# A four-layer graph network on one core: two scatter streams, the first attention regrouped over the engines, and products laid between the norms

## Chip, cores and metric

One Trainium2 chip (trn2), one of its cores. The metric is the device time of one execution in microseconds, as the median of several runs.

## What is computed

1250 nodes with 512 features, 21,250 edges sorted by target, an attribute of 8 heads per edge. Four layers follow each other, each behind a layer norm and ReLU:

```python
def _exphormer_attn(x, edge_index, Wq, Wk, Wv):
    score = jnp.einsum('ehd,ehd->eh', K[src], Q[dst]) * scale
    score = jnp.exp(jnp.clip(score, -5.0, 5.0))[..., None]
    wV = jax.ops.segment_sum(V[src] * score, dst, num_segments=N)
    Z = jax.ops.segment_sum(score, dst, num_segments=N)
    return (wV / (Z + 1e-06)).reshape(N, D)
```

Layer 0 is this attention, a residual and a batch norm; layer 1 is two SAGE convolutions (mean of the neighbours by one weight, the node by another); layer 2 a GCN convolution, batch norm and GELU; layer 3 an attention with a softmax over the edges of a node and a bias per edge. Everything is float32.

## The kernel before, in words

The five engines each run one program; they meet at semaphores alone. TensorE's order is the order of the stages in the block at the end: `ln0`, `qkv0`, `count`, `attend0`, `bn0`, `sage1`, `z1`, `sage2`, `x2`, `gcn`, `qkv3`, `attend3`. Nodes stand in 10 blocks (`NB`) of 125 (`B`), and 1250 columns in three chunks of 417, 417 and 416 (`CHUNKS`).

**Edges.** `counts` holds how many edges join each pair of nodes, dense. The edge attributes go into a dense table in HBM: `zero_table` fills it, and `scatter` (line 645, instruction at 654) adds 170 tiles of 125 rows with indirect DMAs from GpSimd, each waiting for the one before to land. 90 of them (`EARLY_SCATTERS`) are issued in `count_gpsimd`, 80 in `sage1_gpsimd` behind the additions of b2 (line 1164). The weights of a row of nodes are read back by `load_weights` (line 1414).

**First attention** (`attend0_*`, lines 886 to 1065). There are 12 groups (four pairs of heads by three chunks), each of 10 steps, one per block of source nodes. A step of TensorE is `scores` (two products of 64 rows, line 894) and `weighted` (line 908); per two steps there is one `denominators` (four products of 32 columns, line 922). Scores are issued one pair of steps ahead. ScalarE takes the exponential out of PSUM (line 999), VectorE clamps it (1047) and multiplies it with the counts (1053). Once a group, the denominators of the group before are stored, turned into columns (`columns`), inverted, widened, turned back (`spread`) and stored, and `normalise` divides by them. Probabilities lie in a ring of 7 buffers.

**Norms.** `norm_and_turn` (line 167) serves all four. Per block, VectorE adds (`arrive`) and takes statistics, ScalarE takes a root, normalises (201) and stores the turned block (206), and TensorE makes the block (`produce`) and turns it (`turn`, line 226) `ahead` blocks later. PSUM has 8 banks: four for `produce`, four for `turn`.

**Gathers.** `gather` (line 449) multiplies node features with `counts` in bfloat16: 12 units in three groups of four, each over three parts of the features (upper, middle, last), 10 blocks each, so 40 products a pass (line 469). `split` makes the parts on VectorE (442 and 446). Behind the third gather, line 1348 stores.

**The rest.** `z1_vector` (line 1228) makes the masks of the last attention (1234) once the b2 additions are done, and `z1_sync` saves them; `sage2_vector` waits for the saves before it splits. `x2` makes x2 (line 1291) within the second norm, then `xw` (line 400, stores at 1299 and 1300 in turn on ScalarE and VectorE). `qkv3` runs the third norm, then k3, v3 and q3, whose stores wait until x is saved; the saves are queued on SyncE behind `load_weights(0)`, and that behind the last scatter. `attend3_sync` (line 1526) loads weights and mask of row i+2, then stores row i-1 and loads the row of x that `add_out` (line 1742) adds. The transposes of the last attention are line 1589, its first VectorE instruction line 1698.

The lines that order the scatters and the masks:

```python
pool.wait_ge(s_scat, 16 * t)              # scatter, t >= 1
dve.wait_ge(s_b2add, NB)                  # z1_vector
sp.wait_ge(s_scat, 16 * TILES)            # qkv3_sync, before load_weights(0)
```

## Time and profile before

| | us |
|---|---|
| median of 3 runs (lowest to highest) | 1427.82 (1424.94 to 1428.49) |
| the profiled execution | 1423.87 |
| its span, first to last instruction | 1422.0 |

The profile is of one execution. An instruction group's row gives its busy time and the mean of one instruction, then the idle time of its engine before it and what ended that. A float32 product leaves two records, so 80 records are 40 products; a timeline merges neighbours of one line, so its starts are at times better read than its durations. The end of a matmul is modelled.

### The profile page before, as it was taken

What the parts mean: (1) busy time and instruction counts of PE and PEld (TensorE: products, weight loads), DVE (VectorE), ACT (ScalarE), POOL (GpSimd) and SP (SyncE); (2) the same over time, 40 slices, a digit from 0 to 9 for tenths busy, and PEclk for the clock granted to TensorE, in tenths of its full rate; (3) what the DMA queues carried; (4) which work ended last, traced back from release to release, by engine and by line L of the source; (5) the groups of instructions that cost most, each with busy time, mean ns of one, the idle gap of its engine ahead of it and who ended that gap; (6) DMA issues with size and microseconds to landing.
All of it is one profiled execution on the core that took longest, in us unless ns stands there. A gap on an engine that the chain in (4) does not pass through costs nothing. (4 is left out here: it accounts for less than half of the span.)

```text
span 1422.0 us, 19818 instructions
## 1 busy us (share of the span) xinstructions
PE 1306.8 (92%) x8064; PEld 732.4 (52%) x8064; DVE 851.2 (60%) x1417; ACT 518.2 (36%) x882; POOL 536.5 (38%) x244
## 2 busy tenths in 40 slices
PE   5999979999999679998999999959998999999998
PEld 3656753332323255554444444545445777767775
DVE  6898867878787794003412243371117878888885
ACT  5117863434344340011001211161015656665664
POOL 0000000455555455563455553545204444444443
PEclk9999999999999979999999999979999999999999
DMA  7579999211100311102211113111708687787740
GB/s 209 193 236 328 328 333 323 41 3 2 2 3 2 87 14 2 3 2 89 61 3 2 2 2 105 3 3 2 189 33 203 135 183 170 178 183 175 176 106 23
DMA packets 103925, 147.07 MB, mean 103 GB/s; under 512 B 72985, under 2 KB 73615, under 8 KB 101297
## 3 DMA queue, kind: packets, MB, share of 16 engines
q1 hardware_dynamic: 32911, 144.35, 36.9%
q0 software_dynamic: 70720, 1.06, 5.0%
q8 instruction: 71, 1.16, 0.3%
q10 hardware_dynamic: 195, 0.27, 0.1%
q14 instruction: 28, 0.22, 0.1%
HBM read 86.24 MB, written 59.05 MB: 102 GB/s over the span
## 5 line engine op out<-in xcount | busy, mean ns | idle before, releaser
L654 POOL DMA_INDIRECT edge_weights<-mem x170 | 362.4, 2132 | 616.9 <-DMA edge_weights<-mem 616.7
L400 PE MATMUL ps<-mem 128*128 128x417 f32 (+2 forms) x816 | 319.5, 551 | 7.8 <-ACT mem L1437 2.6
L1562 POOL TENSOR_TENSOR mem<-mem 125x1250 f32<-125x1250 f32 x40 | 148.7, 3718 | 253.0 <-ACT mem L1654 253.0
L400 PEld LDWEIGHTS ps<-mem 128*128 128x128 f32 (+1 forms) x816 | 157.1, 194 | 156.7 <-issue 150.3
L469 PE MATMUL ps<-mem 125*128 125x417 bf16 (+1 forms) x1080 | 206.5, 353 | 7.0 <-ACT mem L206 2.1
L469 PEld LDWEIGHTS ps<-mem 125*128 125x128 bf16 x1080 | 105.8, 98 | 107.7 <-issue 12.8
L1654 ACT ACTIVATE mem<-mem 125x1250 f32<-125x1250 f32 x80 | 108.2, 1353 | 127.9 <-DVE mem L1698 127.8
L1698 DVE CUSTOM_DVE_ANT_0 mem<-ps,mem 125x1251 f32<-125x1251 f32 x80 | 113.6, 1458 | 40.8 <-PE ps L1574 33.6
L999 ACT ACTIVATE mem<-ps 125x834 f32<-125x834 f32 (+1 forms) x120 | 98.4, 862 | 100.5 <-PE ps L894 100.5
L1053 DVE TENSOR_TENSOR mem<-mem 125x834 f32<-125x834 f32 (+1 forms) x120 | 123.3, 1028 | 4.1
L894 PE MATMUL ps<-mem 64*125 64x417 f32 (+1 forms) x480 | 104.2, 546 | 11.4 <-issue 6.8
L908 PE MATMUL ps<-mem 125*64 125x417 f32 (+1 forms) x480 | 100.3, 529 | 13.3 <-DVE mem L1053 13.1
L1662 ACT ACTIVATE mem<-ps 125x500 f32<-125x500 f32 (+1 forms) x240 | 108.2, 530 | 7.9 <-PE ps L1589 5.4
L1589 PE MATMUL ps<-mem 125*125 125x125 f32 x800 | 101.7, 282 | 8.7 <-DVE mem L1698 8.2
L1574 PE MATMUL ps<-mem 64*125 64x417 f32 x480 | 99.9, 535 | 2.9 <-DVE mem L1698 2.1
L1589 PEld LDWEIGHTS ps<-mem 125*125 125x125 f32 x800 | 93.0, 192 | 17.5 <-issue 17.3
L1047 DVE TENSOR_SCALAR mem<-mem 125x834 f32<-125x834 f32 (+1 forms) x120 | 76.6, 638 | 36.8 <-ACT mem L999 36.7
L1604 PEld LDWEIGHTS ps<-mem 125*64 125x64 f32 x1600 | 85.3, 136 | 23.7 <-issue 23.7
L1710 DVE SCALAR_TENSOR_TENSOR mem<-mem 125x1250 f32<-125x1250 f32 x40 | 97.1, 2427 | 0.1
L1604 PE MATMUL ps<-mem 125*64 125x125 f32 x1600 | 94.7, 272 | 0.0
L1574 PEld LDWEIGHTS ps<-mem 64*125 64x125 f32 x480 | 48.1, 186 | 50.7 <-issue 29.2
L894 PEld LDWEIGHTS ps<-mem 64*125 64x125 f32 x480 | 40.3, 185 | 62.8 <-issue 49.7
(161 smaller groups left out, 1295.8 us busy)
## 6 DMA issues: line engine op xcount, KB each, us to landing
edge_weights<-mem SPq DMA_DIRECT2D x12, 4072.0 KB, 44.2
mem<-edge_weights SPq DMA_DIRECT2D x10, 4375.0 KB
mem<-edge_keys_row SPq DMA_DIRECT2D x10, 1062.5 KB, 5.6
mem<-edge_weights SPq DMA_DIRECT2D x10, 507.8 KB
mem<-in_x SPq DMA_DIRECT2D x10, 448.0 KB
edge_masks<-mem SPq DMA_DIRECT2D x10, 305.2 KB
mem<-edge_masks SPq DMA_DIRECT2D x10, 273.4 KB
edge_weights<-mem POOLq DMA_INDIRECT x170, 3.6
```

The source lines that it names most:

```text
L400: last = nc.tensor.matmul(bank(u)[:, 0:right.shape[-1]], left, right, start=(j == 0), stop=(j == len(pairs) - 1))
L469: last = nc.tensor.matmul(ps[:, u % 8, 0:cn], left, cpart(counts[:, i, c0:c0 + cn]), start=(n == 0 and i == 0), stop=(n == len(passes) - 1 ...
L654: pool.indirect_dma_start(table, bass.IndirectOffsetOnAxis(ap=widx[:, t:t + 1], axis=0), wsum[:, t, :], None, compute_op=ALU.add).then_inc ...
L894: last = nc.tensor.matmul(ps[0:B, 2 * (it % 2) + hh, 0:cn], kT[half, pr, i * B:(i + 1) * B], aT[half, pr, c0:c0 + cn], start=True, stop=True)
L1053: nc.vector.tensor_tensor(p, p, many_heads, ALU.mult).then_inc(s_mask, 1)
L1562: nc.gpsimd.tensor_tensor(p, p, weights[i % 2][:, :, 2 * pr + 1], ALU.mult).then_inc(s_wp, 1)
L1574: last = nc.tensor.matmul(ps[0:B, 3 * hh + c, 0:WIDE], qT[half, pr, i * B:(i + 1) * B], kflat[half, pr * N + c * WIDE:pr * N + (c + 1) * W ...
L1589: last = nc.tensor.transpose(ps[0:B, 3 * hh + g, j * B:(j + 1) * B], pslot[(2 * s + hh) % 4][:, (j0 + j) * B:(j0 + j + 1) * B], ident[0:B, ...
L1604: last = nc.tensor.matmul(ps[64 * hh:64 * hh + 64, 6, pr * B:(pr + 1) * B], vn[:, j, h * DH:(h + 1) * DH], turnedp[s % 2][hh][:, j, :], st ...
L1654: nc.scalar.activation(pslot[n % 4][:, 0:N], pslot[n % 4][:, 0:N], ACT.Exp, bias=mx[:, n % 4:n % 4 + 1], scale=-1.0).then_inc(s_e3, 1)
L1662: nc.scalar.activation(turnedp[s % 2][hh][:, j0:j0 + nj, :], turned_bank(hh, g), ACT.Copy).then_inc(s_tps, 1)
L1698: nc.vector.tensor_tensor_reduce(pslot[n % 4].rearrange("p (a b) -> p a b", a=3), ps[0:B, 3 * hh:3 * hh + 3, 0:WIDE], masks[i % 2].rearran ...
```

## The change

- Scatters: all 170 are issued in `count_gpsimd`, in turn from two halves of the tiles, each half with a semaphore of its own. Only where edges fall outside the bands do the two wait for each other. The additions of b2 follow them.
- First attention: ScalarE makes relu(score x scale + 5) out of PSUM and then exp(that - 5) in place; VectorE takes the minimum with exp(5) and multiplies by the counts in one instruction, and adds masked blocks into two buffers (six additions a group, `ADDS`). TensorE's denominators read these sums, twice a group. Scores are issued two pairs ahead; ScalarE's small steps per group move.
- Norms: `norm_and_turn` takes work to lay between: the first pass of the first gather beside the turns of the first norm, xw behind those of the second (stored by VectorE alone, source and remainder buffers swapped), v3 behind those of the third. `produce` and `turn` have two banks each there.
- The masks are made in two buffers of their own, with no wait for the additions of b2.
- The additions to the diagonal of `counts` stand before the second norm, not behind it.
- In the last attention the mask is loaded before the weights, and the row of the output and of x go before both.

The diff, cut to its core:

```diff
-            def vector(dve):
+            def vector(dve, follow=None):
...
+                    if follow and i >= ahead + 3:
+                        follow(dve, i - ahead - 3)
                 inverse(NB - 1, 0)
                 inverse(NB - 1, 1)
+                if follow:
+                    for i in range(NB - ahead - 3, NB):
+                        follow(dve, i)
...
-                for i in range(NB + ahead):
+                for i in range(NB + ahead + 2):
                     if i < NB and produce:
                         produce(pe, i)
-                    if i >= ahead:
+                    if ahead <= i < NB + ahead:
                         turn(i - ahead)
+                        if beside:
+                            beside(pe, i - ahead)
+                    if follow and i >= ahead + 2:
+                        pe.wait_ge(stored, past + i - ahead - 1)
+                        follow(pe, i - ahead - 2)
...
+            def block_of_first_pass(pe, i):
+                for u in groups[0]:
+                    m, c0, cn = MC[u]
+                    nc.tensor.matmul(ps[:, u % 8, 0:cn], upper(source[:, i, m * 128:(m + 1) * 128]),
+                                     upper(counts[:, i, c0:c0 + cn]), start=(i == 0), stop=False)
+
+            def pe_(pe, many, packed=None, begun=False):
                 def run(count_parts):
                     for g, group in enumerate(groups):
                         passes = [(part, cpart) for part in range(3) for cpart in count_parts]
                         for n, (part, cpart) in enumerate(passes):
+                            if begun and g == 0 and n == 0:
+                                continue
...
+        s_scat = [sem(f"weights_scattered{j}") for j in range(2)]
+        STREAM = TILES // 2
+
+        def scatter(pool, in_bands):
+
+            for n in range(TILES):
+                k, stream = divmod(n, 2)
+                t = stream * STREAM + k
+                if k:
+                    pool.wait_ge(s_scat[stream], 16 * k)
+                if not in_bands and n:
+                    pool.wait_ge(s_scat[1 - stream], 16 * (k + stream))
                 pool.indirect_dma_start(table, bass.IndirectOffsetOnAxis(ap=widx[:, t:t + 1], axis=0), wsum[:, t, :],
-                                        None, compute_op=ALU.add).then_inc(s_scat, 16)
+                                        None, compute_op=ALU.add).then_inc(s_scat[stream], 16)
...
-        EARLY_SCATTERS = 90
-
         def count_gpsimd(pool):
+            pool.wait_ge(s_outside, 5)
+            found = pool.value_load(outside)
+            pool.wait_ge(s_fill, 16 * FILL_DMAS)
+            pool.wait_ge(s_wsum, BATCHES)
+            pool.wait_ge(e0, 4)
+            with pool.If(found < 1):
+                scatter(pool, True)
+            with pool.Else():
+                scatter(pool, False)
...
+        ADDS = ((2, 0, (0, 2)), (3, 1, (1, 3)), (4, 0, (4,)), (7, 0, (5, 7)), (8, 1, (6, 8)), (9, 0, (9,)))
...
-                    pe.wait_ge(s_exp0, it - 1)
+                    pe.wait_ge(s_low, it - 1)
...
-            def denominators(it):
-
-                g, pr, c, i = steps0[it]
-                cn = CHUNKS[c][1]
-                if i == 1 and g == 0:
+            def denominators(g, half):
+
+                cn = CHUNKS[groups0[g][1]][1]
+                pe.wait_ge(s_acc, len(ADDS) * g + 3 + 3 * half)
+                if g == 0:
                     pe.wait_ge(s_cev, NB - 1)
-                if i == 1 and g >= 2:
+                if half == 0 and g >= 2:
                     pe.wait_ge(s_zb, g - 1)
                 for n in range(4):
-                    hh, odd = divmod(n, 2)
+                    hh, which = divmod(n, 2)
                     last = nc.tensor.matmul(ps[32 * n:32 * n + 32, 6 + g % 2, 0:cn], ones[0:B, 0:32],
-                                            probs[(it - 1 + odd) % RING][:, hh * cn:(hh + 1) * cn],
-                                            start=(i == 1), stop=(i == NB - 1))
+                                            added[which][:, hh * cn:(hh + 1) * cn], start=(half == 0), stop=(half == 1))
                 last.then_inc(s_den, 1)
...
-            scores(0)
-            scores(1)
+            for it in range(4):
+                scores(it)
             pe.wait_ge(s_cev, 4)
             degrees(0, False)
             for it, (g, pr, c, i) in enumerate(steps0):
                 if i % 2 == 0:
                     continue
+                for n in (it + 3, it + 4):
                     if n < len(steps0):
                         scores(n)
+                if g >= 1 and i == 1:
+                    denominators(g - 1, 1)
                 weighted(it - 1)
                 weighted(it)
-                denominators(it)
+                if i == 5:
+                    denominators(g, 0)
...
+            denominators(len(groups0) - 1, 1)
...
+            def exps(it):
+                cn = CHUNKS[steps0[it][2]][1]
+                p = probs[it % RING][:, 0:2 * cn]
+                act.wait_ge(s_low, it + 1)
+                nc.scalar.activation(p, p, ACT.Exp, bias=negated_bound[0:B, :]).then_inc(s_exp0, 1)
+
+            def ramp(it):
+                cn = CHUNKS[steps0[it][2]][1]
                 act.wait_ge(s_sc, it + 1)
                 if it >= RING:
                     act.wait_ge(s_pv, it - RING + 1)
-                    act.wait_ge(s_den, (it - RING) // 2 + 1)
+                    act.wait_ge(s_acc, sums_reading(it - RING))
                 nc.scalar.activation(probs[it % RING][:, 0:2 * cn].rearrange("p (a b) -> p a b", a=2),
+                                     ps[0:B, 2 * (it % 2):2 * (it % 2) + 2, 0:cn], ACT.Relu, bias=bound[0:B, :],
+                                     scale=SCALE).then_inc(s_low, 1)
+
+            for it, (g, pr, c, i) in enumerate(steps0):
+                if i % 2 == 0:
+                    continue
+                ramp(it - 1)
+                ramp(it)
+                exps(it - 1)
+                exps(it)
+                if g == 0 and i in (3, 5, 7):
+                    store_degrees(act, (3, 5, 7).index(i), False)
+                if g >= 2 and i == 1:
+                    store_spread(g - 2)
+                if g >= 1 and i == 5:
                     store_denominators(g - 1)
-                if g >= 1 and i == 5:
+                if g >= 1 and i == 9:
                     widen(g - 1)
-                if g >= 1 and i == 8:
-                    store_spread(g - 1)
+            store_spread(len(groups0) - 2)
...
+            def add_masked(it):
+
+                g, i = divmod(it, NB)
+                cn = CHUNKS[groups0[g][1]][1]
+                for n, (at, which, terms) in enumerate(ADDS):
+                    if at != i:
+                        continue
+                    left, right = ((it - i + j) % RING for j in (terms[0], terms[-1]))
+                    into = added[which][:, 0:2 * cn]
+                    dve.wait_ge(s_mask, it + 1)
+                    if g == 0 and n == 0:
+                        dve.wait_ge(s_cev, NB)
+                    if len(terms) == 1:
+                        dve.wait_ge(s_acc, len(ADDS) * g + n)
+                    elif which == 0 and (g or n):
+                        dve.wait_ge(s_den, 2 * g + (n > 2))
+                    nc.vector.tensor_tensor(into, into if len(terms) == 1 else probs[left][:, 0:2 * cn], probs[right][:, 0:2 * cn],
+                                            ALU.add).then_inc(s_acc, 1)
+
             for it, (g, pr, c, i) in enumerate(steps0):
                 c0, cn = CHUNKS[c]
                 p = probs[it % RING][:, 0:2 * cn]
                 dve.wait_ge(s_exp0, it + 1)
-                nc.vector.tensor_scalar(p, p, LO, HI, ALU.max, ALU.min).then_inc(s_clip, 1)
-                dve.wait_ge(s_clip, it + 1)
-                p = p.rearrange("p (a b) -> p a b", a=2)
                 if g < 3 and i == 0:
                     dve.wait_ge(s_cev, (4, 7, NB)[c])
+                p = p.rearrange("p (a b) -> p a b", a=2)
                 many_heads = counts[:, i, c0:c0 + cn].rearrange("p (a b) -> p a b", a=1).to_broadcast([B, 2, cn])
-                nc.vector.tensor_tensor(p, p, many_heads, ALU.mult).then_inc(s_mask, 1)
...
-                if g >= 1 and i == 4:
+                if g >= 1 and i == 5:
                     invert(g - 1)
-                if g >= 1 and i == 8 and g + 1 < len(groups0):
+                if g >= 1 and i == 9 and g + 1 < len(groups0):
                     normalise(g - 1)
+            add_masked(len(steps0) - 1)
...
-            "ln1", xn, hn, add_bank(s_x1p, s_x1, xn, xld, reloaded=True), turned_block(aT)(s_x1p, s_x1))
+            "ln1", xn, hn, add_bank(s_x1p, s_x1, xn, xld, reloaded=True, banks=2, first=4),
+            turned_block(aT, banks=2, first=4)(s_x1p, s_x1), turn_banks=(6, 2))
...
-            scatter(pool, EARLY_SCATTERS, TILES)
...
-            ln1_pe(pe)
+            ln1_pe(pe, beside=g1[4])
             pe.wait_ge(s_x1, NB)
             pe.wait_ge(*h1_turned)
             found = pe.value_load(many[0:1, :], min_val=0, max_val=EDGES)
-            g1[0](pe, found, s_pack)
+            g1[0](pe, found, s_pack, begun=True)
...
-            dve.wait_ge(s_b2add, NB)
...
-            "ln2", xn, hn, add_bank(s_x2p, s_x2, xn, xn), produce_x2, ahead=2)
+            "ln2", xn, hn, add_bank(s_x2p, s_x2, xn, xn, banks=2), produce_x2, ahead=2, turn_banks=(2, 2))
...
-            ln2_pe(pe)
-            pe.wait_ge(s_w2, 16)
-            pe.wait_ge(s_x2, NB)
-            pe.wait_ge(*h2_turned)
-            xw[0](pe)
+            ln2_pe(pe, lambda pe, j: xw[0](pe, only=j))
...
-            ln2_v(dve)
...
+            ln2_v(dve, lambda dve, j: xw[2](dve, only=j))
+            dve.wait_ge(xw[3]["d"], NB)
             for u in range(NB):
                 sp3[0](dve, u)
+            dve.wait_ge(*h2_turned)
+            for u in range(NB):
                 sp3[1](dve, u)
...
-            ln3_pe(pe)
-            for q in s_w3:
-                pe.wait_ge(q, 16)
+            pe.wait_ge(s_w3[2], 16)
+            ln3_pe(pe, lambda pe, j: v3[0](pe, only=j))
+            pe.wait_ge(s_w3[1], 16)
             pe.wait_ge(s_x3, NB)
             pe.wait_ge(*h3_turned)
             k3[0](pe)
-            v3[0](pe)
+            pe.wait_ge(s_w3[0], 16)
...
-            ln3_v(dve)
+            dve.wait_ge(s_b3, 32)
+            ln3_v(dve, lambda dve, j: v3[2](dve, only=j))
             k3[2](dve)
-            dve.wait_ge(s_b3, 32)
-            v3[2](dve)
...
+            load_mask(sp, 1)
             load_weights(sp, 1)
-            load_mask(sp, 1)
             for i in range(NB):
-                if i + 2 < NB:
-                    sp.wait_ge(s_wt, PAIRS * (i + 1))
-                    sp.wait_ge(s_wp, PAIRS * (i + 1))
-                    load_weights(sp, i + 2)
-                    load_mask(sp, i + 2)
                 if i >= 1:
                     sp.wait_ge(s_ob, i)
                     sp.dma_start(out[(i - 1) * B:i * B, :], xb).then_inc(s_out, 16)
                     sp.wait_ge(s_out, 16 * i)
                     sp.dma_start(xb, xsave[i * B:(i + 1) * B, :]).then_inc(s_xb, 16)
+                if i + 2 < NB:
+                    sp.wait_ge(s_wt, PAIRS * (i + 1))
+                    sp.wait_ge(s_wp, PAIRS * (i + 1))
+                    load_mask(sp, i + 2)
+                    load_weights(sp, i + 2)
```

## Rows read from the trace of the kernel before

**Rows 1.** The page, part 1: busy us, share of the span, instructions.
```profile
PE 1306.8 (92%) x8064; PEld 732.4 (52%) x8064; DVE 851.2 (60%) x1417; ACT 518.2 (36%) x882; POOL 536.5 (38%) x244
```

**Rows 2.** Timeline of TensorE, first attention: start, duration, line, operation, records.
```profile
256.83 1.66 PE L894 MATMUL ps<-mem 64*125 64x416 f32 x8
...
259.97 0.91 PE L922 MATMUL ps<-mem 125*32 125x416 f32 x8
...
264.78 0.69 PE L932 MATMUL ps<-mem 128*105 128x128 f32 x4
...
273.87 0.97 PE L894 MATMUL ps<-mem 64*125 64x417 f32 x4
...
389.99 0.97 PE L894 MATMUL ps<-mem 64*125 64x416 f32 x4
```

**Rows 3.** Groups by line and form: busy us, mean ns | idle before, releasers.
```profile
L654 POOL DMA_INDIRECT edge_weights<-mem x170 | 362.4, 2132 | 616.9 <-DMA edge_weights<-mem 616.7 <-issue 0.2
...
L1654 ACT ACTIVATE mem<-mem 125x1250 f32<-125x1250 f32 x80 | 108.2, 1353 | 127.9 <-DVE mem L1698 127.8
...
L1710 DVE SCALAR_TENSOR_TENSOR mem<-mem 125x1250 f32<-125x1250 f32 x40 | 97.1, 2427 | 0.1
...
L1053 DVE TENSOR_TENSOR mem<-mem 125x834 f32<-125x834 f32 x80 | 82.3, 1028 | 2.7
...
L999 ACT ACTIVATE mem<-ps 125x834 f32<-125x834 f32 x80 | 66.0, 863 | 68.3 <-PE ps L894 68.3
...
L1047 DVE TENSOR_SCALAR mem<-mem 125x834 f32<-125x834 f32 x80 | 50.4, 630 | 28.6 <-ACT mem L999 28.5
...
L414 ACT ACTIVATE mem<-ps 128x417 f32<-128x417 f32 x16 | 8.3, 518 | 45.5 <-PE ps L400 45.5
...
L1215 ACT ACTIVATE mem<-ps,mem 128x417 f32<-128x417 f32 x8 | 4.9, 608 | 112.4 <-PE ps L400 112.4
...
L372 ACT ACT_TABLE_LOAD x1 | 1.3, 1283 | 0.0
...
L349 DVE SCALAR_TENSOR_TENSOR mem<-mem 85x250 f32<-85x250 f32 x1 | 0.4, 415 | 0.0
```

**Rows 4.** Timeline of ScalarE, first attention.
```profile
308.11 1.62 ACT L999 ACTIVATE mem<-ps 125x834 f32<-125x834 f32 x2 [1.95 <-PE ps L894]
```

**Rows 5.** Timeline of GpSimd: the first scatter.
```profile
250.69 2.14 POOL L654 DMA_INDIRECT edge_weights<-mem  x1 [247.36 <-DMA edge_weights<-mem]
```

**Rows 6.** Timeline of TensorE, from the end of z1 to the third gather.
```profile
668.36 0.70 PE L500 MATMUL ps<-mem 128*125 128x128 f32 x4 [3.86 <-DVE mem L414]
...
670.88 9.92 PE L469 MATMUL ps<-mem 125*128 125x417 bf16 x40 [1.81 <-DVE mem L414]
...
682.12 59.71 PE L469 MATMUL ps<-mem 125*128 125x417 bf16 x320 [1.32 <-DVE mem L442]
...
807.49 7.03 PE L1291 MATMUL ps<-mem 128*125 128x512 f32 x16
...
859.34 67.24 PE L469 MATMUL ps<-mem 125*128 125x417 bf16 x360 [1.77 <-DVE mem L1300]
```

**Rows 7.** Timeline of TensorE: the first gather, behind the first norm.
```profile
520.39 69.64 PE L469 MATMUL ps<-mem 125*128 125x417 bf16 x360 [2.13 <-ACT mem L206]
```

**Rows 8.** Timeline of VectorE, the split behind the first norm.
```profile
515.99 6.10 DVE L442 TENSOR_TENSOR mem<-mem 125x512 f32<-125x512 f32 x10
```

**Rows 9.** Timeline of ScalarE, third norm: the first stored turn.
```profile
945.25 0.57 ACT L206 ACTIVATE mem<-ps 128x500 f32<-128x500 f32 x1
```

**Rows 10.** Timeline of TensorE, k3, v3 and q3.
```profile
956.59 82.33 PE L400 MATMUL ps<-mem 128*128 128x417 f32 x208 [1.34 <-ACT mem L206]
...
1041.52 24.12 PE L400 MATMUL ps<-mem 128*128 128x417 f32 x64 [2.60 <-ACT mem L1437]
```

**Rows 11.** Waits in the last attention: us in total, times, longest.
```profile
DVE mem L1742 <- DMA mem<-x_saved: 19.3, 7, 4.0
...
PE ps L1589 <- DVE mem L1698: 7.4, 6, 3.2
```

142 lines of the change are left out of this document (67 added, 75 removed).

## Prediction

> **What bounds the kernel now.** I read the page first: TensorE is busy 92% of the span, twice as much as ScalarE and half as much again as VectorE [rows 1]. So time leaves only where TensorE gets less work or where it waits. I then read its timeline stage by stage, and the groups by form.
>
> In the first attention TensorE runs a fixed beat. Two steps take 3.98 us: from 256.83 to 264.78 are two beats, and in each the scores and weighted sums take 3.14 (256.83 to 259.97) and one set of denominators 0.84. Twelve groups of five beats follow; five of them go from 273.87 to 389.99, so one takes 23.2 us [rows 2]. Five beats are 19.9; the other 3.3 are `columns`, `spread` and two short waits. ScalarE and VectorE follow behind: per step an exponential of 863 ns, a clamp of 630 and a product of 1028 [rows 3]. Two exponentials back to back take 1.62 [rows 4], so the second begins 0.76 after the first: about 0.1 of each duration is covered by the next.
>
> **First attention.** Removed: denominators fall from five sets a group to two, 36 sets in all, at 0.84 us: 30 us of TensorE. Also the two waits per group, if scores two pairs ahead cover them. TensorE then has 5 x 3.14 + 2 x 0.84 + 1.1 = 18.5 us per group (the 0.69 of `columns` [rows 2], less overlap, and as much again, an estimate, for `spread`).
>
> ScalarE gets a second pass over each step. The ramp reads PSUM with a bias column. Such a bias costs 608 against 518 ns at 417 elements [rows 3], so I take 863 + 90 = 953 ns, 0.85 after overlap. The exponential now reads SBUF with a bias: 1353 ns at 1250 elements, and at 0.83 ns an element ((863 - 518)/417) that is 1006 at 834, 0.90 after overlap. Ten steps: 17.5; three small activations (like the 518 row) add 1.3: 18.8 us per group.
>
> VectorE loses the clamp (120 x 0.63) and gains six sums of 834 elements a group, 72 in all, each like the product, 1028. The product becomes a min-and-multiply of the same inputs: the contiguous scalar-tensor-tensor of 250 elements took 415 [rows 3], and 584 more elements at the product's rate give about 1.02. So 16 x 1.03 less 0.1 of overlap is 14.9, plus inversion and normalising, an estimate of 2.6: 17.5 us.
>
> All three engines come within 1.5 us of each other, ScalarE last. One hand-over is new. `normalise(g-1)` on VectorE stands behind product 9 of group g, but waits for `store_spread(g-1)`, which ScalarE issues only after the first pair of group g+1; queued behind it are that group's products, and TensorE's second denominators wait for the last sum. Following one group: after the last product and its sum VectorE is free 3.5 us behind ScalarE's last exponential, waits 1, normalises until 2.5 after the next pair's exponential, and delivers the last sum 1.9 later. TensorE asks for it at 4.2 on that scale and gets it at 4.4; it makes the loss up before ScalarE needs the next scores. So I add 0.6 for hand-overs: 19.4 us a group. That saves 3.8 x 11 = 42 us; the first group, where degrees fill TensorE, gives 2 and the tail, with one more sum and a later normalise, takes 2 back. **42 us**; bounds: 49 (18.8 a group) and 19 (21.5, ScalarE by whole durations without overlap).
>
> **Scatters.** GpSimd now issues all 170 ahead of the additions of b2, which had 90 ahead of them. Today a scatter is 2.13 us busy, and (616.9 - 247.4)/169 = 2.2 us idle until it has landed [rows 3, 5]; with a second stream that idle time holds the other stream's issue. From 250.7, 170 x 2.13 to 2.5 end between 613 and 676, the additions 13 later. The new x2 stage needs them near 692: a start near 685 (742 less the 57 saved ahead of it, below) and one block of 7.03 [rows 6]. I cost it at nothing; its cover is that margin. The bound above is the rival below. The later stages gain: `load_weights(0)` no longer waits for the scatters, so the saves of x don't queue behind it.
>
> **First norm.** The gather's first pass (40 products) goes between the turns. Its stage afterwards was 360 products in 69.64 us; at the undisturbed rate of 59.71/320 = 0.187 [rows 6, 7] the remaining 320 take 59.7. They need the upper remainders, done at 515.99 + 6.10 = 522.1 [rows 8]. End at 581.9 for 590.0: 8, of which I take **7.5**; not less than 2, if TensorE, now with 1.7 us of work per 1.6 us of norm, is late. The two-bank hand-over instead of four costs nothing: the addition that frees a bank is done within one turn.
>
> **Masks apart.** The mask work no longer waits for the b2 additions, so it lies under z1. Gone are the 3.86 us before the last turn-back, and the excess of the first pass (670.88 to 682.12 for 40 products that need 7.5): 3.7 [rows 6]. **7.5**, at least 4.
>
> **x2 and xw.** After the last x2 block (807.49 + 7.03) until the third gather at 859.34 are 44.8 us, for two turns (1.2), 40 products, 80 records, at the x2 rate of 0.44 per record (35.2) and a wait of 1.8 [rows 6]. Interleaving hides the other 6.6. The splits come after all stores now: 6.1 for the uppers against a first pass of 7.5, so they stay hidden with 1 us of margin. The diagonal additions move ahead of x2's norm, under its first block. **5.7**; 3 to 7.
>
> **Third norm with v3.** v3 can begin once ScalarE has stored turn 0, at 945.8 [rows 9]; between that and k3 at 956.59 lie 10.8 us with eleven sets of transposes, 5.2. The idle 5.6 is filled. The 2.60 before the last q3 products, where stores waited for the saves of x, goes too [rows 10]. **8.2**; 4 to 11.
>
> **Last attention.** The mask load and the row of x go ahead of the weights. VectorE waited 19.3 us for rows of x, but TensorE waited only 7.4 for VectorE [rows 11]. I take **8**, nearest to what TensorE felt; 4 to 12, since the weights themselves now land later, with a row of slack except in row 1.
>
> **Sum:** 42 + 7.5 + 7.5 + 5.7 + 8.2 + 8 = 79. The profiled execution took 1423.87 (span 1422.0), so 1345; it stands 4 below the median of the runs shown, which gives 1427.8 - 79 = 1349.
>
> **Rivals.**
> The second stream does not overlap (slower). If a scatter is only taken up when the one before has landed, each takes 4.3 us, and 170 end near 985 with the additions near 998: VectorE stands at x2's wait for b2 until then, about 306 us behind 692, and TensorE with it: 1655. The point at which it decides: over 2.5 us per scatter x2 begins to wait, at 2.99 the whole gain is gone. Against it: idle time of GpSimd ends with landing alone, and the streams wait on semaphores of their own [rows 3, 5]. The Trainium skill speaks for it: "DMA: Bandwidth & Descriptors", section "SWDGE vs HWDGE vs iDMA", says that only one software queue is allocated; no row here has two scatters in flight. 0.06.
>
> Tables (slower). Exponential and Relu alternate; if each change reloaded a table at the 1.3 us of its own instruction, two loads a pair would give 120 x 1.28 = 154 us over the 60 pairs, on the engine that is last: 1503. The rule of the Trainium skill in "ScalarE: Activation LUTs", section "Table sets: the hidden batching unit", has Relu in every set, and the trace agrees: one load (the row of line 372) serves Exp, Square, Relu and Copy until line 1012 asks for Sqrt [rows 3]. 0.02.
>
> The hand-over dominates: VectorE's normalising delays the last sum so far that ScalarE waits for scores, or activations don't overlap. A group takes 20.5 to 22: 1361 to 1378. For it: three engines within 1.5 us leave no slack. 0.22.
>
> Min-and-multiply is dear. The other scalar-tensor-tensor, of 1250 elements with a strided input, took 2427 [rows 3], 1.94 ns an element; at that price ten take 16.2 and VectorE 24.3 a group, 1.1 above today: 1349 + 54 = 1403. The contiguous row speaks against it. 0.06. That losses eat everything: 0.02.
>
> **How the numbers follow.** Forecast 0.62, and it gives 1349. About 0.3% can be told from no change. Faster by more: 0.62 + 0.22 + 0.06 = 0.90; within: 0.02; slower: 0.08. Summing the best bounds gives 95 us (1333), the worst 36 (1392). The range 1332 to 1388 takes in the hand-over rival and most bounds; outside are dear VectorE, both slower rivals and the corner of the bounds.
>
> **What would show it.** Right: groups of 19 to 20 us in attention 0, ScalarE over 90% busy there, no table load between; scatters 2.0 to 2.3 apart, ending before 680; no wait of x2's addition for GpSimd; the second gather starting under 2 us after the turn-back; xw between x2 products. Wrong: a group over 21, a gap of ScalarE for scores, scatters over 2.5 apart.

## The result, and the profile after

The changed kernel takes 1359.68 us (median of 4 runs, 1356.76 to 1362.88) against 1427.37 in the same job: ratio 0.9528, 95% interval 0.9502 to 0.9555. The profiled execution took 1358.38 with a span of 1356.6. So 68 us went; 79 were forecast, and the time is 11 above the forecast, inside the range. The two profiled executions, from which the stages below are read, differ by 65.

Read stage by stage, from the start of one stage on TensorE to the start of the next, the agreement is much worse than the total says:

| Stage | before, us | after, us | gain | forecast |
|---|---|---|---|---|
| first attention | 293.2 | 245.7 | 47.5 | 42 |
| first norm and gather | 94.1 | 91.8 | 2.3 | 7.5 |
| z1 to second gather's end (masks apart) | 150.4 | 141.6 | 8.8 | 7.5 |
| x2 and xw | 116.7 | 133.7 | **-16.9** | 5.7 |
| third gather to third norm | 75.8 | 75.8 | 0 | 0 |
| third norm, v3, k3, q3 | 131.3 | 121.6 | 9.7 | 8.2 |
| last attention | 355.6 | 341.3 | 14.2 | 8 |

These rows of the page after answer to [rows 1, 3]:

```profile
PE 1259.3 (93%) x7776; PEld 724.0 (53%) x7776; DVE 838.6 (62%) x1374; ACT 626.6 (46%) x997; POOL 553.5 (41%) x246
...
L677 POOL DMA_INDIRECT edge_weights<-mem x170 | 375.8, 2210 | 325.7 <-issue 291.0
...
L1129 DVE SCALAR_TENSOR_TENSOR mem<-mem 125x834 f32<-125x834 f32 (+1 forms) x120 | 118.8, 1015 | 19.5 <-ACT mem L1040 18.7
L1048 ACT ACTIVATE mem<-ps,mem 125x834 f32<-125x834 f32 (+1 forms) x120 | 108.7, 964 | 9.9 <-PE ps L934 9.6
L1040 ACT ACTIVATE mem<-mem 125x834 f32<-125x834 f32 (+1 forms) x120 | 112.8, 1000 | 0.0
```

TensorE has 47.5 us less work, and the three new prices (min-and-multiply 1015 ns, ramp 964, exponential 1000) are those of the forecast (1020, 953, 1006) within 12 ns. The scatters' idle time fell from 616.9 to 325.7 us, of which 244 lie ahead of the first.

The timeline of TensorE after (start, duration, line, records, and in brackets the idle time ahead of the row and who ended it) answers to [rows 2, 6, 7, 10]:

```profile
272.36 0.91 PE L962 MATMUL ps<-mem 125*32 125x416 f32 x8 [0.31 <-DVE mem L1118]
...
291.50 0.91 PE L962 MATMUL ps<-mem 125*32 125x417 f32 x8 [0.53 <-DVE mem L1118]
...
463.12 0.62 PE L234 MATMUL ps<-mem 125*128 125x125 f32 x4 [0.89 <-ACT mem L214]
...
465.56 0.62 PE L234 MATMUL ps<-mem 125*128 125x125 f32 x4 [0.63 <-ACT mem L214]
...
480.96 59.78 PE L492 MATMUL ps<-mem 125*128 125x417 bf16 x320 [1.43 <-DVE mem L457]
...
616.26 67.15 PE L492 MATMUL ps<-mem 125*128 125x417 bf16 x360 [0.91 <-DVE mem L429]
...
720.53 8.99 PE L1372 MATMUL ps<-mem 128*125 128x512 f32 x16 [22.37 <-DVE mem L1226]
...
817.86 67.22 PE L492 MATMUL ps<-mem 125*128 125x417 bf16 x360 [1.62 <-DVE mem L1379]
...
904.55 1.07 PE L234 MATMUL ps<-mem 125*128 125x125 f32 x4 [1.69 <-ACT mem L214]
```

An attention group takes 19.1 us here (272.36 to 291.50; 19.0 on average over nine groups), with a wait of 0.3 to 0.5 for VectorE's last sum. In the first norm the turns of neighbouring blocks are 2.4 us apart (463.12, 465.56), each behind a wait for L214, the store of a turned block. So VectorE's split into upper and remainder parts starts late:

```profile
474.80 6.10 DVE L457 TENSOR_TENSOR mem<-mem 125x512 f32<-125x512 f32 x10
```

That is 23.9 us after the norm's first product (450.86), where it was 17.9 before (515.99 [rows 8], first product at 498.14). The rest of the gather starts when this row ends. The row that matters most in the whole trace is that at 720.53: TensorE stands 22.4 us, because VectorE hasn't added x2's first block (L1226). The timeline of GpSimd shows why:

```profile
289.60 2.77 POOL L677 DMA_INDIRECT edge_weights<-mem  x1 [0.31 <-issue]
292.67 2.50 POOL L677 DMA_INDIRECT edge_weights<-mem  x1 [0.30 <-issue]
...
702.84 1.99 POOL L677 DMA_INDIRECT edge_weights<-mem  x1 [0.31 <-issue]
704.79 12.26 POOL L1247 TENSOR_TENSOR mem<-mem 125x512 f32<-125x512 f32 x10
```

The scatters do overlap, but from the first (247.7) to the last (702.84) they are 2.69 us apart. The additions of b2 behind them end at 717.05; x2 has two banks, so TensorE stops after two blocks. All 170 were forecast to end by 676 at the latest, the additions by 689. "Scatters over 2.5 apart" is one of the signs that the prediction named for being wrong, and it came, with the wait of x2's addition for GpSimd that was not to be. The signs for the attention came out right: the group, ScalarE busy 99% from 260 to 430 us, no table load there.

### The profile page after: what moved, and what is told of

It is laid out like the page before. It is cut to its first block and busy times, and to the rows that moved or that the text cites. A ratio compares the mean times of both kernels' runs of the same rounds, so it can differ in the third digit from the quotient of the medians.

```text
span 1356.6 us, 19393 instructions
## 1 busy us (share of the span) xinstructions
PE 1259.3 (93%) x7776; PEld 724.0 (53%) x7776; DVE 838.6 (62%) x1374; ACT 626.6 (46%) x997; POOL 553.5 (41%) x246
## 5 line engine op out<-in xcount | busy, mean ns | idle before, releaser
L677 POOL DMA_INDIRECT edge_weights<-mem x170 | 375.8, 2210 | 325.7 <-issue 291.0
L415 PE MATMUL ps<-mem 128*128 128x417 f32 (+2 forms) x816 | 316.0, 543 | 4.5 <-DMA mem<-in_wk 3.4
L415 PEld LDWEIGHTS ps<-mem 128*128 128x128 f32 (+1 forms) x816 | 153.5, 191 | 143.2 <-issue 139.3
L492 PE MATMUL ps<-mem 125*128 125x417 bf16 (+1 forms) x1040 | 194.1, 348 | 4.0 <-DVE mem L1379 1.6
L492 PEld LDWEIGHTS ps<-mem 125*128 125x128 bf16 x1040 | 100.6, 97 | 97.7 <-issue 3.5
L1129 DVE SCALAR_TENSOR_TENSOR mem<-mem 125x834 f32<-125x834 f32 (+1 forms) x120 | 118.8, 1015 | 19.5 <-ACT mem L1040 18.7
L1048 ACT ACTIVATE mem<-ps,mem 125x834 f32<-125x834 f32 (+1 forms) x120 | 108.7, 964 | 9.9 <-PE ps L934 9.6
L1040 ACT ACTIVATE mem<-mem 125x834 f32<-125x834 f32 (+1 forms) x120 | 112.8, 1000 | 0.0
L219 ACT ACTIVATE mem<-mem 125x1 f32<-125x1 f32 x40 | 11.8, 294 | 208.8 <-DVE mem L195 208.7
L1534 POOL TENSOR_TENSOR mem<-mem 125x512 f32<-125x512 f32 x10 | 12.3, 1270 | 219.7 <-ACT mem L214 219.7
```

Source lines behind the costliest of these rows:

```text
L415: last = nc.tensor.matmul(bank(u)[:, 0:right.shape[-1]], left, right, start=(j == 0), stop=(j == len(pairs) - 1))
L492: last = nc.tensor.matmul(ps[:, u % 8, 0:cn], left, cpart(counts[:, i, c0:c0 + cn]), start=(n == 0 and i == 0), stop=(n == len(passes) - 1 ...
L677: pool.indirect_dma_start(table, bass.IndirectOffsetOnAxis(ap=widx[:, t:t + 1], axis=0), wsum[:, t, :], None, compute_op=ALU.add).then_inc ...
L1040: nc.scalar.activation(p, p, ACT.Exp, bias=negated_bound[0:B, :]).then_inc(s_exp0, 1)
L1048: nc.scalar.activation(probs[it % RING][:, 0:2 * cn].rearrange("p (a b) -> p a b", a=2), ps[0:B, 2 * (it % 2):2 * (it % 2) + 2, 0:cn], ACT ...
L1129: nc.vector.scalar_tensor_tensor(out=p, in0=p, scalar=HI, in1=many_heads, op0=ALU.min, op1=ALU.mult).then_inc(s_mask, 1)
```

## The experiments

**The wait for b2.** GpSimd issues the additions after the 100th scatter, not after the last:

```diff
+                if n == 100:
+                    add_b2(pool)
                 k, stream = divmod(n, 2)
...
                 count_gpsimd(pool)
-                sage1_gpsimd(pool)
```

> The additions of b2 are issued on GpSimd after 100 of the 170 scatters instead of behind all of them; nothing else changes. Theory (GpSimd's queue holds x2 back): the wait of 22.4 us before the third x2 block goes, with the slower 8.99 us block behind it, so the time falls by 22 to 25 us to about 1336; the scatters themselves end some 13 us later, near 715, and nobody feels it before the load of the weights. Rival (x2 waits for something else that ends at the same time, or the addition itself is late by the earlier norm): within 5 us of the changed kernel.

Measured: 1332.88 us (1332.13 to 1335.89), ratio 0.9315, interval 0.9263 to 0.9366: 27 less than the change. TensorE's timeline of this kernel:

```profile
682.81 20.84 PE L1374 MATMUL ps<-mem 128*125 128x512 f32 x48 [0.78 <-DVE mem L1234]
...
791.98 67.21 PE L492 MATMUL ps<-mem 125*128 125x417 bf16 x360 [1.62 <-DVE mem L1381]
```

x2's three first blocks run through, and the stage takes 109.2 us against 116.7 before: 7.5 gained, where 5.7 were forecast. So the late scatters cost 24.5 us (133.7 less 109.2): the wait of 22.4 and the slower block behind it, 8.99 us for 7.03. This kernel beats both, and is the base of the runs below unless they say otherwise.

**Do the streams overlap?** Each scatter waits for the one before it, of the other stream:

```diff
-                if not in_bands and n:
+                if n:
```

> On top of the early b2 additions, each scatter also waits for the one before it in the other stream, so that only one is in flight, as before the change. Theory: scatters are 4.0 to 4.3 us apart again and end near 970; x2 has its b2 additions near 690 or a little later (100 scatters end near 670), and the last 70 scatters hold the additions of bo and the load of the weights, so the saves of x come late and q3's stores wait: 20 to 50 us slower than the kernel with early additions alone. Rival (the second stream is worth nothing once the additions are early): within 5 us of it.

Measured: 1537.0 us (1533.49 to 1539.14), far over the 20 to 50 expected. TensorE's timeline:

```profile
798.02 8.60 PE L1374 MATMUL ps<-mem 128*125 128x512 f32 x16 [101.82 <-DVE mem L1228]
...
1169.24 11.25 PE L415 MATMUL ps<-mem 128*128 128x417 f32 x26 [100.20 <-ACT mem L1508]
```

and GpSimd's:

```profile
775.81 1.99 POOL L679 DMA_INDIRECT edge_weights<-mem  x1 [2.52 <-DMA edge_weights<-mem]
780.32 1.99 POOL L679 DMA_INDIRECT edge_weights<-mem  x1 [2.52 <-DMA edge_weights<-mem]
```

The whole rows, duration min/median/max and first and last start, chained and then in the base:

```profile
L679 POOL DMA_INDIRECT edge_weights<-mem x170: 1984/1992/9896, 249.3 to 1118.0; - x170
...
L679 POOL DMA_INDIRECT edge_weights<-mem x170: 1984/1999/5990, 250.6 to 716.9; - x170
```

Where nothing else delays it, a chained scatter takes 4.5 us; over the whole run, without the 13 us of additions between them, the chained ones are 5.1 us apart (the first hundred 5.4) and the free ones 2.7. The overlap is real. My expectation had the right waiters and the wrong price: at 4.0 to 4.3 a scatter the first 100 were to be out near 670 and the last near 970. Here the 100th was issued at 780.3, so x2 waited 102 us for b2, and the last ended at 1120, with the additions of bo and the saves of x behind it, for which q3's stores wait (100 us). The rival of the prediction that the streams don't overlap (1655, one wait of 306) had 4.3, too little as well. Why a chained scatter costs more than one of before (2.13 busy and 2.2 idle [rows 3, 5]) stays open.

**The attention undone.** The changed kernel (additions of b2 behind all scatters) with the first attention of the kernel before, on all engines; on ScalarE:

```diff
-                ramp(it - 1)
-                ramp(it)
-                exps(it - 1)
-                exps(it)
+                nc.scalar.activation(probs[it % RING][:, 0:2 * cn].rearrange("p (a b) -> p a b", a=2),
+                                     ps[0:B, 2 * (it % 2):2 * (it % 2) + 2, 0:cn], ACT.Exp, scale=SCALE).then_inc(s_exp0, 1)
```

> The changed kernel with the whole first attention of before (exponential out of PSUM, clamp, a set of denominators per two steps, scores one pair ahead); scatters in two streams and everything else as changed. Theory (terms overlap: the scatters' end, not the stages ahead of it, sets when x2 can go on): the attention takes 47 us more, but the 22 us wait at x2 vanishes under it, so the time is 1380 to 1387. Rival (the terms add): 1407. GpSimd's busy time per scatter within this attention tells whether the clamp or the two-input instructions delay it: 2.2 us if the new additions are what raised it to 2.5, 2.5 or more if the clamp is as bad.

Measured: 1384.26 us (1381.75 to 1385.13), 24.6 above the change, though the stage itself is 49.0 us longer (294.6 for 245.7): x2 starts at 731 and finds b2 added, so the 22.4 us wait isn't there. So half of what the attention gained was given back at x2, since the last scatter is issued at 703 in either case. That is why terms of this kernel don't add. Its scatters, by form, from 270 to 420 us:

```profile
L677 POOL DMA_INDIRECT edge_weights<-mem x60 | 133.3, 2222 | 19.9 <-issue 17.7 <-DMA edge_weights<-mem 2.2
```

60 in 153.2 us, 2.55 apart; with the new attention 56 in 153.0, 2.73 apart at 2414 ns each. The new attention slows them while it runs.

**What sets the attention's 19.0 us.** From the second group on, the sums of exponentials are taken over 32 columns. The kernel leaves out the rest of the denominators, so its output is not that of the others:

```diff
-                    nc.vector.tensor_tensor(into, into if len(terms) == 1 else probs[left][:, 0:2 * cn], ...
+                    some = 32 if g else 2 * cn
+                    nc.vector.tensor_tensor(into[:, 0:some], into[:, 0:some] if len(terms) == 1 else probs[left][:, 0:some], ...
```

> Same base; the sums of exponentials in attention 0 are taken over 32 columns instead of 834 from the second group on (left out: the rest of the denominators). It takes some 5 us a group from VectorE, while PE and ScalarE do the same work. Theory (the group of 19.0 us is set by ScalarE's 18.8 and PE's 18.5, and VectorE's last sum costs PE 0.3 to 0.5): 18.5 to 18.8 a group, 2 to 5 us less, 1328 to 1331, and scatters in the attention 2.4 to 2.6 apart for 2.7, since VectorE's two-input instructions stretch them. Rival (VectorE's chain behind each exponential sets the group): under 18.4, over 6 us less. If the scatters stay 2.7 apart, the stretching has another cause.

Measured: 1327.79 us (1324.25 to 1331.36), 5 less. TensorE's timeline:

```profile
289.65 0.91 PE L964 MATMUL ps<-mem 125*32 125x417 f32 x8
...
400.91 0.91 PE L964 MATMUL ps<-mem 125*32 125x417 f32 x8
```

Six groups in 111.26 us, 18.54 each, and from 260 to 430 us TensorE is busy 170.00 of 170 us: TensorE's sum of the prediction (18.5) is the floor, and VectorE's chain adds 0.45. ScalarE does the same work in 18.54 too, so the 18.8 reckoned for it is no floor; its records fill the 170 us as well, so what it alone would need isn't shown. Groups by form, 270 to 420 us:

```profile
L679 POOL DMA_INDIRECT edge_weights<-mem x61 | 133.3, 2185 | 19.9 <-issue 17.7 <-DMA edge_weights<-mem 2.2
L1042 ACT ACTIVATE mem<-mem 125x834 f32<-125x834 f32 x58 | 61.1, 1228 | 0.0
```

The scatters went from 2410 to 2185 ns, 2.51 apart for 2.71: VectorE's sums do stretch them. From the first scatter to the last it is 450.4 us for 466.3 in the base, 16 less. And the exponential's row rose from 998 to 1228 ns in a shorter group, the ramp's from 960 to 1192. Ten of each make 24.2 us in a group of 18.54, so back to back an activation starts before the one ahead of it ends, and its duration is not its price.

**The first norm: how far ahead.** Turned blocks two instead of three behind the products:

```diff
-            turned_block(aT, banks=2, first=4)(s_x1p, s_x1), turn_banks=(6, 2))
+            turned_block(aT, banks=2, first=4)(s_x1p, s_x1), ahead=2, turn_banks=(6, 2))
```

> On top of the early b2 additions, the first norm turns a block two blocks later instead of three. Theory (with two banks for turned blocks, a turn waits for a store that ScalarE issues four blocks later, which made the first norm 30.1 us long, 7.9 longer than before the change): ScalarE's store moves one block ahead, the waits of TensorE for line 214 within the first norm mostly go, and the norm takes 25 to 27 us; the time falls by 4 to 5 us against the kernel with early additions. Rival (the beside products make TensorE the bound of the norm, 1.7 us of work a block): nothing changes, or under 1.5 us.

Measured: 1334.89 us (1333.91 to 1335.95), no gain. The waits for L214 stay (three of some 1.3 us for three of 1.8), and from the norm's first product to the gather it is 32.7 us for 29.3. The theory falls. By the code, the turn of a block and the store of an earlier one both follow `ahead`, so the distance between them stays.

**The first norm: which store.** ScalarE stores turned block i-3 in round i, not i-4 (in the norms with products ahead of them):

```diff
-                    if i >= ahead + 1:
-                        store(i - ahead - 1)
+                    if i >= ahead + late:
+                        store(i - ahead - late)
```

with `late` 0 there and 1 in the others.

> Base: the kernel with the b2 additions after 100 scatters (1332.9 us, first norm stage 30 us). Only change: where a norm has a product step, ScalarE stores turned block i-ahead instead of i-ahead-1 behind norm(i-1). Theory (in the first norm PE can't turn block i-3 before ScalarE has stored block i-5, which it issues in the newest loop but one, one loop too late, so that two blocks take a whole chain of addition, statistics, norm and store): the first norm falls from about 30 to 23-26 us and the short wait of the third norm goes: 4 to 8 us less, 1325 to 1329. Rival (40 products of 0.19 us beside the turns fill PE, or VectorE's chain sets the pace): within 1.5 us of 1332.9.

Measured: 1330.34 us (1327.88 to 1332.85), 2.5 less than the base, where 4 to 8 were expected. The kernel before took 1448.8 us in this job and 1427 to 1432 in the others, so ratios would mislead; the stages of this run that the edit doesn't touch agree with the base (z1 to the second gather's end 141.55 for 141.56 us), and stages are what is compared here. TensorE's timeline:

```profile
454.69 1.09 PE L235 MATMUL ps<-mem 125*128 125x125 f32 x4 [0.76 <-ACT mem L210]
...
457.82 1.04 PE L235 MATMUL ps<-mem 125*128 125x125 f32 x4
...
460.60 0.59 PE L235 MATMUL ps<-mem 125*128 125x125 f32 x4
...
464.09 0.62 PE L235 MATMUL ps<-mem 125*128 125x125 f32 x4
...
465.77 0.62 PE L235 MATMUL ps<-mem 125*128 125x125 f32 x4
...
467.41 0.59 PE L235 MATMUL ps<-mem 125*128 125x125 f32 x4
...
476.04 61.34 PE L493 MATMUL ps<-mem 125*128 125x417 bf16 x320 [2.60 <-DVE mem L458]
```

The mechanism is right: blocks are 1.65 us apart for 2.5 (the sets of turns at 464.09, 465.77, 467.41). The size is not. From the first product to the gather it is 26.9 us for 29.3, and the last 2.6 of them are a wait for the upper remainders (L458), which VectorE starts only behind the whole norm, 20.8 us after the first product; before the change it was 17.9. Of the 2.9 us between these, 2.6 stand in the first blocks. Their turns are 3.1 and 2.8 us apart (454.69, 457.82, 460.60), and in the kernel before they were 1.6 and 1.75:

```profile
503.68 0.65 PE L226 MATMUL ps<-mem 125*128 125x125 f32 x4 [1.79 <-ACT mem L201]
...
505.27 1.09 PE L226 MATMUL ps<-mem 125*128 125x125 f32 x4 [0.51 <-ACT mem L201]
...
507.02 1.04 PE L226 MATMUL ps<-mem 125*128 125x125 f32 x4
```

The stretches of this run say why: us, then the busy times of TensorE, its weight loads, VectorE, ScalarE and GpSimd, then TensorE's granted clock.

```profile
450.00:456.00 6.00, 4.93 (x20) 3.78 (x20) 5.39 (x15) 2.07 (x5) 4.39 (x4) 0.50 0.25 36
...
474.00:478.00 4.00, 1.96 (x9) 0.99 (x10) 4.00 (x8) 0.54 (x1) 3.39 (x3) 0.92 0.23 7
478.00:482.00 4.00, 4.00 (x16) 1.83 (x15) 4.00 (x7) 0.00 (x0) 3.59 (x2) 0.66 0.12 2
```

The norm begins behind a stop of 6.8 us and runs its first blocks at a clock of 0.50, the level of 1.2 GHz. There the turn, the four products beside it and the next block's transposes take 3.1 us, and TensorE sets the pace. And the gather itself takes 61.34 us for 59.78: the clock fell for a part of 478 to 482, after TensorE had stood 2.6 us. So from the first product to z1 only 0.6 is gained (90.5 for 91.1).

From the third norm to the last attention, where the wait of 1.7 is gone as expected, the stage takes 118.6 us for 121.2. Only 1.0 of that is surely the edit's: in four of the other runs, whose edits leave this stage as in the base, it took 119.6, with the first products of v3 at the full clock (3.60 us for 4.84).

**Who is late in the attention.** On top of the last run, the second half of the denominators is put behind the next group's first weighted sums:

```diff
-                if g >= 1 and i == 1:
-                    denominators(g - 1, 1)
                 weighted(it - 1)
                 weighted(it)
+                if g >= 1 and i == 1:
+                    denominators(g - 1, 1)
```

> As the run before it (stores one block earlier) and in attention 0 the second half of a group's denominators stands behind the first pair of weighted sums of the next group, not ahead of it. Theory (PE's wait of 0.3 to 0.5 us per group for VectorE's last sum of exponentials delays the scores, and is made up by nobody): 2 to 4 us less than the run before it. Rival (ScalarE, busy 99 percent, sets the group's 19 us, and PE makes such a wait up): within 1 us of it, and the group stays at 19.0 to 19.1.

Measured: 1331.12 us (1330.26 to 1333.88), no gain, and the attention's stage is 2.5 us longer than in the run before it. The denominators no longer wait; the weighted sums do:

```profile
427.10 0.92 PE L951 MATMUL ps<-mem 125*64 125x416 f32 x4 [0.39 <-DVE mem L1132]
```

Ten such waits make 4.7 us, where eleven for the sum made 4.9, and a group takes 19.2. VectorE's chain is late whatever asks first. The theory falls; the rival's time came, but not by its mechanism, under which the group would have stayed at 19.0.

**The first norm undone** (four banks each, the gather's first pass behind):

```diff
-            turned_block(aT, banks=2, first=4)(s_x1p, s_x1), turn_banks=(6, 2))
+            turned_block(aT)(s_x1p, s_x1))
...
-            ln1_pe(pe, beside=g1[4])
+            ln1_pe(pe)
```

> Same base; the first norm as in the kernel before: four banks each for products and turned blocks, the gather's first pass behind it. Theory (the interleaving loses by the two banks of turned blocks, 2.5 us a block instead of 1.6, most of what it saves; by the stages 91.1 against 94.1 us from the first product to z1): 2 to 4 us more, 1335 to 1337. Rival (the interleaving is worth the forecast 7.5): 6 to 9 more.

Measured: 1339.3 us (1337.52 to 1342.67), 6.4 more, the rival's number. But the timeline says that most of it is something else:

```profile
472.02 68.77 PE L492 MATMUL ps<-mem 125*128 125x417 bf16 x360 [1.71 <-ACT mem L214]
544.18 2.29 PE L1262 MATMUL ps<-mem 128*125 128x128 f32 x10 [3.39 <-issue]
```

with the stretch around the second row:

```profile
544.00:547.00 3.00, 2.47 (x11) 2.20 (x11) 0.49 (x2) 0.00 (x0) 2.43 (x2) 0.50 0.08 1
```

From the first product to the gather's end are 91.0 us against 89.1 of the base: the interleaving is worth 1.9, about what the theory had. Another 4.1 are a stop of 3.4 us in front of ten transposes, in which TensorE waits for nothing that the profile shows, and the transposes themselves at the lower clock (2.29 us for 1.33; granted 0.50, that is 1.2 GHz). z1's products behind them take 1.8 more, and the third norm's stage 1.6 less, as in the other runs named above. Before, the same place cost 0.5. What stops TensorE there stays open, and with it what the interleaving is worth beyond these 1.9.

**xw behind the second norm:**

```diff
-            ln2_pe(pe, lambda pe, j: xw[0](pe, only=j))
+            ln2_pe(pe)
+            pe.wait_ge(*h2_turned)
+            xw[0](pe)
```

and the same on VectorE.

> Base as in the first run (1332.9 us). The products of xw stand behind the whole second norm on PE and VectorE, not between its blocks. Theory (the interleaving hides the tail of the norm, 6.6 us by the trace of before, less what the wider x2 stage costs): 5 to 8 us more, 1338 to 1341. Rival (its gain is lost in the x2 stage, that VectorE or ScalarE paces): within 2 us.

Measured: 1338.72 us (1338.61 to 1342.04), 5.8 more; from x2's start to the third gather 115.9 for 109.2, 6.8 more. TensorE's timeline has the tail of the norm back:

```profile
759.16 2.24 PE L234 MATMUL ps<-mem 125*128 125x125 f32 x8 [2.90 <-ACT mem L214]
762.08 36.16 PE L415 MATMUL ps<-mem 128*125 128x512 f32 x80 [0.68 <-ACT mem L214]
799.85 60.33 PE L492 MATMUL ps<-mem 125*128 125x417 bf16 x323 [1.62 <-DVE mem L1381]
```

**v3 behind the third norm:**

```diff
-            ln3_pe(pe, lambda pe, j: v3[0](pe, only=j))
+            ln3_pe(pe)
+            pe.wait_ge(*h3_turned)
+            v3[0](pe)
```

and the same on VectorE.

> Base as in the first run (1332.9 us). The products of v3 stand behind the whole third norm on PE and VectorE. Theory (v3 fills PE's idle time in the norm): 6 to 10 us more, 1339 to 1343. Rival (the norm stage with fewer banks is longer whatever stands in it, so that most of the gain came with the removal of the waits for the saves of x): 0 to 4 us more.

Measured: 1345.73 us (1344.38 to 1346.66), 12.9 more, over the theory's 6 to 10; from the first product of the norm to the last attention 131.6 us for 121.3, 10.4 more. The timeline of its third norm:

```profile
881.30 1.07 PE L234 MATMUL ps<-mem 125*128 125x125 f32 x4 [0.55 <-ACT mem L214]
...
884.07 1.07 PE L234 MATMUL ps<-mem 125*128 125x125 f32 x4 [0.85 <-ACT mem L214]
...
891.66 3.08 PE L234 MATMUL ps<-mem 125*128 125x125 f32 x12 [1.72 <-ACT mem L214]
```

v3 does fill idle time, but not all of the 10.4 is that: the rival has a part. From the norm's first product to the products behind it are 26.6 us, where the kernel before, with four banks each, took 21.5. With two banks of turned blocks and nothing between them, the waits for L214 lie open.

**SP's order in the last attention**, once wholly as before (both edits), once with only the second (the weights ahead of the mask):

```diff
-                if i >= 1:
-                    sp.wait_ge(s_ob, i)
...
                 if i + 2 < NB:
...
-                    load_mask(sp, i + 2)
                     load_weights(sp, i + 2)
+                    load_mask(sp, i + 2)
+                if i >= 1:
+                    sp.wait_ge(s_ob, i)
...
```

> Base: the kernel with the b2 additions after 100 scatters (1332.9 us, last attention 341 us, its rows 32.65 us apart). The order of SP's transfers in the last attention is put back: weights ahead of the mask, and both ahead of the output and the row of x. Theory (this order is the whole gain of the last attention, 355.6 to 341.3 us): 12 to 16 us more, 1345 to 1349, with VectorE's waits for the row of x back. Rival (part of that gain came from the earlier load of row 0's weights and mask, which stays): 5 to 9 more.

> Same base; only the weights go ahead of the mask again, output and row of x stay first. Theory (the wait for the row of x, 7.4 us of PE and 19.3 of VectorE before, was the larger part): 2 to 5 us more than 1332.9. Rival (the mask is what the first product of a row waits for, as it is needed some 5 us ahead of the weights): 8 to 14 more, with waits for the mask at the start of the rows.

Measured: 1345.83 us (1342.95 to 1352.84) and 1350.24 (1345.79 to 1351.51). By stage, the last attention takes 353.4 and 361.3 us, against 341.4 of the base. Waits in the first of the two (us in total, times, longest):

```profile
DVE mem L1814 <- DMA mem<-x_saved: 18.3, 7, 3.8
...
PE ps L1661 <- DVE mem L1770: 8.1, 6, 2.9
```

and in the second:

```profile
DVE mem L1770 <- DMA mem<-edge_masks: 28.6, 8, 5.3
...
PE ps L1661 <- DVE mem L1770: 12.4, 8, 3.0
```

The old order costs 12.0 of the 14.2 us gained. The second run refutes my theory of it: with the row of x alone ahead, the waits for it are gone, but nothing is gained over the old order. Its medians are 4.4 us apart and the runs overlap; the stages of the two profiled executions are 8 apart, and these are the fastest of four in one case and the slowest in the other. The waits are now for the mask, as the rival said, and cost more than its 8 to 14 (17.4 by the medians). By the order of the code the loads then stand behind SP's waits for the finished row, and the mask, which a row needs first, comes last of all. The mask alone ahead was not run, so how the gain divides between the two edits is open.

## Why the prediction was right, and where not

The time lies in the range because misses of both signs made up for each other, which is luck: without the x2 wait the stages add up to 90 us gained, not 79.

- **First attention, 42; measured 47.5.** Mechanism right, prices right; the term mis-sized is ScalarE's 18.8 us a group, on which 0.6 for hand-overs was put. It is no floor: with VectorE's sums cut short a group takes 18.54, TensorE's own sum, and ScalarE's records overlap by more than the 0.1 that I took. The hand-over adds 0.45, so 19.0 for 19.4. Eleven groups at 0.4 are 4.4 of the 5.5. "ScalarE last" was wrong: the late one is VectorE.
- **Scatters, nothing; measured 24.5.** The step that failed is "170 x 2.13 to 2.5 end between 613 and 676". A scatter is 2.21 us busy on average, some 0.3 lie between two issues where nothing is waited for, and 16 waits for a landing, 34.6 us in all, add 0.2; together the 2.69 from start to start. The sum had the busy time of before and assumed that the other stream's issue fills the rest; neither the gap nor the landings that two streams don't hide were in it, nor VectorE's new sums, which are worth 16 us over the 170 (0.09 each). The decision point that the prediction gave, 2.5, fits: 22.4 us of wait are 0.13 a scatter, so x2 would not have waited at 2.56. The upper bound was put at the same number without a row that excluded more, and between 2.5 and 4.3 no case was priced.
- **"The two-bank hand-over instead of four costs nothing": wrong.** Reasoned for the products' banks, where it holds; the turned blocks too went from four banks to two, and ScalarE frees one only in the next round but one. VectorE's split starts 6.1 us later after the first product than before, out of 8.1 reckoned, and 2.3 of 7.5 are left. The run with the store moved shows a second cause that the prediction's bound touched ("1.7 us of work per 1.6 us of norm"): at the clock of 0.50 of the first blocks it is 3.1 us of work.
- **Masks apart 7.5 (8.8), xw 5.7 (7.5 once x2 doesn't wait), third norm 8.2 (9.7):** sizes near, and the waits that were to go are gone. Undoing xw gives 6.8. Undoing v3 gives 10.4, with the two-bank waits in it. The masks had no run of their own; the gain there is read from the stage alone.
- **Last attention, 8; measured 14.2.** I took what TensorE felt for VectorE, 7.4, as the gain. In the run with the old order TensorE again shows 8.1 of waits, but the stage is 12.0 longer. ScalarE's waits for VectorE's first instruction of a step (L1770) rise by 12.6 in total (113.6 to 126.2), GpSimd's for ScalarE by 13: the delay goes round by them. That this is the path was read from these sums, not tested.
- **Rivals.** The streams do overlap: where nothing delays them scatters are 2.29 us apart (1.99 and a gap of 0.30), chained 4.5. The prediction had cited for the rival the Trainium skill, "DMA: Bandwidth & Descriptors", section "SWDGE vs HWDGE vs iDMA", that only one software queue is allocated; by these numbers that doesn't keep two scatters from being in flight. No table load shows between Exp and Relu, and min-and-multiply costs 1015 ns. The hand-over that dominates (20.5 us a group or more) did not come either.

## What to carry to other kernels

When an engine's queue gets more work ahead of something that others need, take the slowest rate that its neighbours could cause, find every waiter behind it, and put the needed work early in the queue: ten additions moved by 70 scatters were worth 27 us here. When banks are halved, follow each of the rings, and ask in which round its slot is freed. When work is laid beside a norm that follows a stop, reckon its first blocks at the clock that the trace grants there. A transfer order is one decision: half of it gained nothing here.

## What the runs showed of the hardware

Two indirect DMAs issued back to back keep 0.30 us between them, and with a semaphore each they are in flight together: 2.29 us from start to start, against 4.5 when each waits for the one before. Most are busy 1.98 to 2.00 us (the median of the 170 is 1.99). Beside the attention's products and sums the mean is 2.41, and 2.19 with the sums cut down to 32 columns. After TensorE had stood 2.6 us, until 476.04, its granted clock was 0.92 from 474 to 478 and 0.66 from 478 to 482, at full work in the latter, and a gather of 59.8 us took 61.3; the two other runs with a stop of 2.6 us there took 61.0 and 61.3, and behind stops of 1.4 us it took 59.8. Activations back to back showed durations of 0.96 and 1.00 us in a loop of 19.0 us, and 1.19 and 1.23 for the same work in 18.5.
